# Products and copies that put row maxima into a stack, issued one step later

**Profiler page.** The page is one execution under the profiler, slowest core; times in us unless marked ns, Lnnn a source line. Parts: engine busy times, 40 slices in busy tenths (PEclk is TensorE's granted clock), DMA queues, the critical chain, the costliest instruction groups (busy, mean ns, idle before and its releaser), DMA issues.

```text
span 533.1 us, 9525 instructions; the slowest of 8 cores (525.2 to 533.1 us)
## 1 busy us (share of the span) xinstructions
PE 465.2 (87%) x3026; PEld 314.0 (59%) x3026; DVE 320.8 (60%) x694; ACT 282.9 (53%) x684; POOL 140.6 (26%) x265
## 2 busy tenths in 40 slices
PE   3999999999999799999899998999998588862993
PEld 1899999998655344454344454444444136752983
DVE  2685509187689388577595774986774014562462
ACT  4401100101466767778766878777668465741451
POOL 3031100201524312234112334122213202443353
PEclk9999999999999999999999999999999787996898
DMA  7861601133000133300334002339200510016010
GB/s 188 266 200 61 204 1 46 30 73 67 1 1 2 28 73 72 117 0 10 72 70 138 1 1 42 75 63 214 100 1 11 129 40 5 22 42 163 16 34 24
DMA packets 22883, 36.01 MB, mean 68 GB/s; under 512 B 6092, under 2 KB 17260, under 8 KB 22738
## 3 DMA queue, kind: packets, MB, share of 16 engines
q1 hardware_dynamic: 21426, 32.31, 24.3%
q0 software_dynamic: 1408, 3.09, 2.0%
HBM read 23.45 MB, written 6.30 MB: 56 GB/s over the span
## 4 chain that ended last, share of the span: by engine, by line
PE 62%; DVE 10%; issue 9%; ACT 7%; POOL 4%; DMA 3%; ACTq 2%; DVEq 1%; POOLq 0%; another core or an unknown queue 0%; SPq 0%
PE ring L595 25%; PE O L595 20%; PE CV L595 16%; DVE rm L1130 5%; ACT P L931 3%; ACTq L1007 2%; DMA raw<-x 1%; POOL out L1460 1%; POOL sorted_rows L1452 1%; ACT stack_second L923 1%; POOL rmp L1372 1%; PE CV L763 1%; DMA sorted_rows<-tok_rows,slots 1%; DMA tile_rows<-sorted_rows 1%; POOL rm L1376 1%
## 5 line engine op out<-in xcount | busy, mean ns | idle before, releaser
L1130 DVE TENSOR_REDUCE rm<-ring 120x1 f32<-120x360 f32 x384 | 184.5, 526 | 70.1 <-PE ring L595 65.6
L931 ACT ACTIVATE P<-ring 120x360 f32<-120x360 f32 x384 | 153.1, 475 | 56.0 <-PE ring L595 47.7
L595 PE MATMUL ring<-stack_second 96*120 96x360 bf16 (+1 forms) x384 | 99.1, 336 | 9.8 <-ACT P L931 6.7
L595 PE MATMUL ring<-big 96*120 96x360 bf16 (+1 forms) x384 | 98.8, 327 | 3.3 <-ACT P L931 2.2
L595 PEld LDWEIGHTS ring<-stack_second 96*120 96x120 bf16 (+1 forms) x384 | 47.9, 134 | 60.7 <-issue 29.3
L595 PEld LDWEIGHTS ring<-big 96*120 96x120 bf16 (+1 forms) x384 | 48.6, 132 | 41.2 <-issue 20.9
L595 PE MATMUL O<-x_parts,wch 128*128 128x360 f32 x196 | 60.4, 371 | 0.0
L1372 POOL CAST rmp<-rm 120x6 bf16<-120x6 f32 x96 | 20.2, 210 | 145.8 <-DVE rm L1139 114.8
L595 PE MATMUL CV<-x_parts,wch 128*128 128x360 f32 x196 | 52.9, 346 | 0.0
L595 PE MATMUL O<-P,v_second 120*32 120x360 f32 x384 | 40.7, 497 | 2.0 <-ACT P L931 2.0
L963 ACT ACTIVATE P<-ring,b 128x120 f32<-128x120 f32 x104 | 29.0, 362 | 25.1 <-PE ring L595 20.4
(11 more groups left out here) (146 smaller groups left out, 555.9 us busy)
## 6 DMA issues: line engine op xcount, KB each, us to landing
raw<-x SPq DMA_DIRECT2D x8, 594.0 KB, 4.9
big<-parts SPq DMA_DIRECT2D x96, 45.0 KB, 2.1
stack_second<-parts SPq DMA_DIRECT2D x96, 45.0 KB, 2.1
w<-c_w SPq DMA_DIRECT2D x16, 256.0 KB, 5.1
sorted_rows<-c_empty SPq DMA_DIRECT2D x2, 1572.2 KB, 17.5
tile_rows<-sorted_rows SPq DMA_DIRECT2D x4, 483.8 KB, 7.1
raw<-x SPq DMA_DIRECT2D x3, 540.0 KB, 3.7
big<-w_conv SPq DMA_DIRECT2D x2, 640.0 KB, 9.2
```

The source lines that it names most:

```text
L595: return nc.tensor.matmul(out_ap, lhsT, rhs, start=start, stop=stop, skip_group_check=True, **kw)
L931: nc.scalar.activation(P[n % NP][:, j % 2, :], half(use)[0:KB, :], ACT.Exp, scale=SCALE).then_inc(read[slot(use)], 1)
L1130: nc.vector.tensor_reduce(rm[u % 2][:, n // 2, n % 2:n % 2 + 1], half(use)[0:KB, :], AX.X, ALU.max).then_inc(read[slot(use)], 1)
```

**Starting point.**

| what | value |
|---|---|
| time, median of 3 runs | 534.32 us (533.88 to 563.19) |
| profiled execution | 534.88 us, span of its slowest core 533.1 us |
| spans of the 8 cores | 525.2 to 533.1 us |
| TensorE matmuls (PE) busy | 465.2 us, 87% |
| TensorE weight loads (PEld) busy | 314.0 us, 59% |
| VectorE (DVE) busy | 320.8 us, 60% |
| ScalarE (ACT) busy | 282.9 us, 53% |
| GpSimd (POOL) busy | 140.6 us, 26% |
| chain that ended last | PE 62%, DVE 10%, issue 9%, ACT 7% |

**Task.**

```python
h = tok(x)                                   # (16, 720, 128)
# in both attention blocks:
scores  = einsum('bqhd,bkhd->bhqk', q, k) / sqrt(16)
weights = softmax(scores, axis=-1)           # exp(scores - row maximum) / sum
out     = einsum('bhqk,bkhd->bqhd', weights, v)
```

**Patch.** The products that put the row maxima into the stack, and ScalarE's copies behind them, are issued two steps after the step in which the head's last maximum is made, where it was one. The reductions and GpSimd's splitting stay where they were. The last head's products and copies go from step 10 to step 11 of a unit; the others from steps 3, 5, 8 to 4, 6, 9 (even units) and from 4, 6, 8 to 5, 7, 9 (odd units). The ring of PSUM banks is dealt out in the order of the program, so the banks that later tiles get move with it. The first unit's maxima, made beside the convolution, are untouched.

```diff
 AHEAD = (0, 0, 1, 0, 1, 1, 1, 0)
+ROW_LAG = 2
 MAX_STEPS = ((0, 10), (1, 9))
...
 def heads_in(u, s):
 
-    if s == 0 and u == 0:
+    if u == 0 and s < ROW_LAG:
         return 0, range(0)
-    if s == 0:
-        return u, heads_of(*next_max(u - 1, STEPS - 1))
-    return u + 1, heads_of(*next_max(u, s - 1))
+    if s < ROW_LAG:
+        return u, heads_of(*next_max(u - 1, STEPS + s - ROW_LAG))
+    return u + 1, heads_of(*next_max(u, s - ROW_LAG))
```

**Predicted.** Unit ends should run at the exponentials' pace, but TensorE and ScalarE stall for GpSimd's parts. 534.3 - 5.0 + 1.2 = 530.5 us, with perhaps 0.5 from small waits; predicted 530 us, range 526 to 534.5.

**Effect.** Change in run time: -0.53%.

| | before | after |
|---|---|---|
| time, median of 6 runs each | 534.28 us | 531.33 us |
| ratio, 95% interval | | 0.9947 (0.9922 to 0.9972) |
| span of the slowest core in the profiled run | 533.1 us | 530.1 us |
| TensorE's idle time before the products, waiting for GpSimd, 150 to 400 us | 5.0 us, 4 times | none |
| attention, first weighted product to the end of unit 6, median of 8 cores | 260.15 us | 257.31 us |

The kernel got 0.5% faster, about 2.8 us. The last row is read from the starts of instructions on each core. A unit's end is the start of ScalarE's copy of its last weighted sums. The cores of one profiled execution agree within 0.7 us before and 1.1 us after, so this stretch resolves more than the whole time does. It lost 2.84 us, as much as the whole.

A forecast was written before the change was run, and what follows sets the result against it.

The forecast's parts named there:

- The size of the gain at one end: At a unit's end, step 11's scores and exponentials fill the wait for GpSimd's parts: 1.3 us gained per end.
- The wait that I had feared: At a unit boundary, the next unit's fourth score waits for the last copies, 0.82 us, now directly ahead of its first exponentials.
- the forecast's way to a slower kernel: At all seven boundaries the fourth score's wait starves ScalarE and delays the layer norm chain, about 1.2 us each, ending at 538.
- The number of ends: TensorE's 5.0 us of waits in 4 cases were taken for the even units' ends: 4 x 1.3 = 5 us gained.
- The odd ends: Odd units' ends, where the output projection delays TensorE anyway: three boundaries gain nothing, may lose 3 x 0.4 = 1.2 us.
- my 5.0 us: Total gain forecast from filling TensorE's waits for GpSimd at the even units' ends, 4 x 1.3 us.
- The step that failed: Filling the stalls at the four even units' ends was counted as gain, 4 x 1.3 = 5 us.
- some small gains besides: Small waits of the other heads that vanish may give 0.5 us.

**Why the prediction was right, and where its sum was off.**

**The cause of the gain.** At the ends of units 2 and 4 TensorE and ScalarE both stood still, for 1.50 and 1.41 us, because five small operations in a row on GpSimd, 1.7 us from the first to the last, were needed for the last head's products, which stood at the end of step 10. One step later they find their input ready, and step 11's scores and exponentials run in the time that was idle. Units 2 and 4 got 1.24 and 1.25 us shorter. Two runs show that this is the cause. With only the last head moved, units 2 and 4 gained 1.23 and 1.26 us. With the order left as it was and GpSimd's five operations cut to one, the stall at the end of unit 2 vanished too, and the unit was 1.53 us shorter; so the order and the PSUM banks dealt by it aren't needed for that gain.

In units 0 and 5 the cause is mixed. At the end of unit 0 TensorE stood as long, but ScalarE, which had another copy to make (at 175.32 us), only 0.72 us (core 1 of the kernel before):

```profile
177.20 0.49 PE L595 MATMUL ring<-minus,rmp 120*32 120x120 bf16 x6 [1.49 <-POOL rmp L1372]
...
177.57 0.82 ACT L923 ACTIVATE big<-ring 32x360 bf16<-32x360 f32 x2 [0.72 <-PE ring L595]
```

So the stall of both was worth less there: the last head's move alone gained 0.60 us, GpSimd's work cut to one operation 0.70. With the other three heads' products moved and the last head's left where it was, units 0 and 5 gained 1.11 and 1.02 us, as much as with all moved (1.03 and 1.05), although TensorE still stood 0.94 us at the end of unit 0. One other wait of TensorE in unit 0, for VectorE's `xc` of a layer norm, goes from 0.85 to 0.32 us wherever these three heads move, and only there.

**The size of the gain at one end was right.** I had put 1.3 us on it, a little less than the idle time of 1.50 us. The wait that I had feared did appear: the next unit's fourth score waits 0.5 to 0.8 us for the copies at the ends of units 0, 2, 4 and 6. It doesn't starve ScalarE, which goes from eight exponentials over the two copies (253.25) to the next four (254.10) without a gap. So the forecast's way to a slower kernel, 1.2 us lost at all seven ends, didn't come.

**The number of ends was wrong.** I had taken four waits with 5.0 us in all for four even units with about 1.3 us each. They were three of 1.50 us and one of 0.57 us, at the end of unit 5; at one of the three, in unit 0, only 0.72 us of it was idle on ScalarE too; unit 6 had only 0.28 us to gain, a little later than the stretch that I had read, and it lost 0.32 us, most of it by the move of the other three heads, which alone costs 0.27 (the last head's alone 0.06). A total with a count and a longest hides this: three times the longest already makes 4.5 of the 5.0 us.

**The odd ends came out another way.** I had expected three losses of 0.4 us. Unit 3 lost 0.21 us, which the last head's move alone also costs (0.21), while moving the other three costs 0.01. Unit 5 gained 1.05 us: its 0.57 us stall went, and the third head's copies came a step later, where ScalarE had waited 0.92 us.

```profile
361.71 0.49 PE L595 MATMUL ring<-minus,rmp 120*32 120x120 bf16 x6 [0.57 <-POOL rmp L1372]
```

Either half of the change takes this stall away alone and gains 0.52 and 1.02 us, so the two share one idle time in part; what else fills it wasn't separated. That the gains add up to nearly my 5.0 us is therefore partly luck: unit 5, which I had put among the losers, gained what I had given to unit 6.

**The step that failed: what unit 0 gains was counted, and unit 1 gave it back.** Unit 0 got 1.03 us shorter and unit 1 1.22 us longer. Early in unit 1 TensorE waits for the second image's stack, which comes by DMA and came only 0.4 us earlier, counted from the first weighted product (41.05 us before, 40.68 after). That wait was there before (0.80 to 1.43 us on the eight cores) and grew to 1.40 to 1.98 us. In seven of eight cores the granted clock then fell to 0.91 in the 20 us around it, where it had been 1.00 on all eight. The core that kept 1.00 did the first half of unit 1 in 18.43 us; two cores with the same length of wait (1.49 and 1.50 us beside its 1.51) and a clock of 0.91 took 18.99 and 18.98 us, so by these three cores the lower clock cost about 0.55 us. Without the wait the first half of unit 1 took 16.66 to 16.69 us on every core before; after, 16.92 us on the core that kept its clock and 17.35 to 17.51 us on the seven others. So of the 1.27 us that this half lost, by my estimate, about half a microsecond each is the longer wait and the lower clock, and a quarter is the new order.

```profile
181.95 0.36 PE L596 MATMUL ring<-stack_second 96*120 96x360 bf16 x1 [1.51 <-DMA stack_second<-parts]
180.00:200.00 20.00, 17.39 (x120) 8.45 (x116) 15.54 (x37) 13.16 (x34) 3.02 (x11) 1.00 0.39 73
...
182.49 0.37 PE L596 MATMUL ring<-stack_second 96*120 96x360 bf16 x1 [1.50 <-DMA stack_second<-parts]
180.00:200.00 20.00, 18.28 (x119) 8.62 (x118) 14.56 (x34) 12.83 (x33) 3.00 (x11) 0.91 0.36 73
```

The first two lines are of the core that kept its clock, the others of one of the seven. With the old order put back in unit 0 alone, the clock stayed at 1.00 on all cores, unit 1 lost nothing, and the time to the end of unit 6 was 257.15 us beside 257.31 with the change everywhere: filling one of the three large stalls was worth nothing. A second run points the same way without any change of order: with GpSimd's five operations cut to one, unit 0 got 0.70 us shorter and unit 1 1.14 us longer.

The sum, then: 1.03 + 1.24 + 1.25 + 1.05 = 4.57 us gained in units 0, 2, 4 and 5, and 1.22 + 0.21 + 0.32 = 1.75 us lost in units 1, 3 and 6; 2.8 us remain. I had 5.0 gained and 1.2 lost, some small gains besides, and 530 us; measured were 531.33 us, inside the range of 526 to 534.5.

The Trainium skill says on the page "TensorE: Matmul & The Clock Gate", section "HAM oscillation — how this bites in real kernels", that a wait for a transfer between groups of matmuls can make the next group start at the lower clock. The trace agrees on seven of eight cores (on one, products of 0.32 us took 0.51 us behind a wait of 1.68 us); on the eighth the clock stayed at 1.00 behind a wait of 1.51 us.

One thing stays open. With GpSimd's work cut to one operation, the later step should have had little left to gain, and in unit 2 that is so (0.17 us). As a whole it still gained 2.6 us up to the end of unit 6 (257.82 to 255.19 us), mostly in units 0 and 1, where the clock and the stack transfer play a part, and in unit 4, where with the short work alone a transfer's wait of 0.43 to 1.01 us stood that the later step doesn't have. The stall on GpSimd explains the gain of the change in units 2 and 4; it isn't the only thing that the later step is good for.

**What to carry to other kernels.**

Where two engines stand still together for a third, it can pay to put independent work between the cause and its use: here the same stall went when the use came a step later, when the chain before it was shortened, and partly when other work was moved ahead of it. Count such stalls one by one in the timeline rather than from a total, and for each ask what stands next: if a transfer with a time of its own stands behind it, the gain turns into a wait. One late transfer can also cost more than its wait, when TensorE comes back at a lower clock.

**What the runs showed of the hardware.**

A wait of TensorE between 1.4 and 2.0 us was followed by a lower clock in some cores and not in others: in the kernel after, waits of 1.49 and 1.50 us with a mean clock of 0.91 over 20 us, a wait of 1.51 us with 1.00. The length of this wait alone doesn't sort the cores of the other kernels either: with the last head alone moved one core had 0.91 behind a wait of 1.24 us, and with the other three moved one had 1.00 behind 1.74 us. The full level is 2.4 GHz, the lower one 1.2 GHz. On core 1 TensorE's waits just ahead of it were no longer than before the change: 0.86 and 0.68 us in the kernel after, and 0.96 and 1.49 us in the kernel before, where the clock stayed at 1.00. What decides it isn't shown.

Five operations of GpSimd on 120x6 elements, each waiting for the one before, took 0.20 to 0.21 us each at the end of unit 2, with 0.17 to 0.18 us of idle time between two: 0.7 us of the 1.7 us chain is the step from one to the next.
